# GINE layer, 200,000 edges on one core: all 40 tiles of an iteration gathered by GpSimd, none by TensorE

## The chip, the cores and the metric

The kernel runs on one core of a Trainium2 chip (trn2). The metric is the device time in microseconds (us), as the median of several runs. The profile is of one execution; its span runs from the first to the last instruction.

## What is computed

One message-passing layer over a graph of 6250 nodes and 200,000 edges, all in float32. `src` and `dst` give the two ends of each edge; `dst` is sorted. The reference, cut to what matters:

```python
def layer(x, edge_attr, We, be, W1, b1, W2, b2, gamma, beta, eps, src, dst):   # x 6250x128, edge_attr 200000x64
    msg = relu(x[src] + edge_attr @ We + be)                # 200000 x 128
    aggr = segment_sum(msg, dst, num_segments=6250)
    h = (1.0 + eps) * x + aggr
    h = relu(h @ W1 + b1) @ W2 + b2
    mu, var = mean(h, axis=0), var(h, axis=0)
    h = (h - mu) * rsqrt(var + 1e-5) * gamma + beta
    return relu(h) + x
out = layernorm(x + layer(...), axis=-1)
```

## The kernel before

**Tiling.** A tile is 128 edges, one to a partition. Four tiles make a group (`GROUP = 4`), five groups a part (`SPAN = 5`, 20 tiles), two parts an iteration (`PARTS = 2`, so `SLOTS = 10` groups and 40 tiles). There are 39 iterations (`ITERS`), which is 390 groups or 1560 tiles, and three last tiles that are done apart. Iterations 2 to 36 are a hardware loop on every engine; iterations 0, 1, 37 and 38 are written out (`run`).

**One group `n`.** TensorE computes the edge product `edge_attr @ We + be` of its four tiles into a PSUM bank (`linear`, L851, eight passes for four float32 matmuls). GpSimd fetches the rows `x[src]` from HBM into `xg`, one indirect DMA to a tile (`gather`, L381). VectorE makes a one-hot of the destinations within a window of 64 nodes (`one_hot`, L622), adds `xg` to the edge product (`add_x`, L632), and adds an earlier window's sum into the accumulator `accT` (`add_window`, L672). ScalarE applies the relu (L486). TensorE sums the messages into the window with the one-hot as one operand (`window`, L857).

**The last tile of each part.** In iterations 1 to 37 the 20th tile of each part is not gathered by GpSimd (`special`): there are 74 such tiles. Instead the three bfloat16 parts of x, whose sum is the float32 x, lie in SBUF (`x3`, 49 blocks of 128 nodes). SyncE loads the tile's `src` to all partitions (`load_srcb`, L314), VectorE compares it with the node numbers of 13, 13, 13 and 10 blocks at a time (`select`, L656), TensorE multiplies these one-hots with `x3` in 49 matmuls of 384 columns (`gather` on TensorE, L879), spread over the first four groups of the part, and the three parts of the result are put together by one copy on ScalarE (L484) and three adds on VectorE (L637, L639, L641).

**Making `x3`.** ScalarE's queue loads x by rows (L445, L447) before ScalarE scales xT into `accT` (L451, L453). During iteration 0, ScalarE rounds to bfloat16 (`part`, L476) and VectorE subtracts to get what is left (`remains`, L664).

**What sets the order.** Each engine runs its own program in order, and semaphores join them. GpSimd waits before each group of iteration i for `s_pre` of the same group in iteration i-1, since it writes to the same `xg` slot, and at each part for the indices (`s_idx`). SyncE loads the indices and edge attributes of a part (L308, L309) when the part before that used the same buffers has been gathered (`s_xg`) and its edge products are done (`s_lin`). During iteration 38 the first 12 chunks of the two dense products run between the groups (`early`); the rest, the batch normalization, the transposes and the layer normalization follow after the last group.

Of the kernel before, what the change touches and what calls it, by code (L numbers as in the profile page):

```python
# [5 lines left out]
def gine_layer_kernel(  # L6
# [35 lines left out]
    bf16 = mybir.dt.bfloat16  # L42
# [28 lines left out]
    START = 1  # L71
    PIECE = -(-NBLK // (SPAN - 1))
    PIECES = [(b, min(PIECE, NBLK - b)) for b in range(0, NBLK, PIECE)]
    NQ = len(PIECES)
# [15 lines left out]
    with ctx:  # L90
# [3 lines left out]
        def sem(name):  # L94
            return ctx.enter_context(nc.semaphore(name))
# [26 lines left out]
        x3 = sb("x3", [P, NBLK, 3, HID], bf16)  # L122
        node = sb("node", [P, NBLK], i32)
        srcb = [sb(f"srcb{h}", [P, P], i32) for h in range(PARTS)]
        sel = sb("sel", [P, 2, PIECE, P], bf16)
        got = sb("got", [P, 3, HID])
# [30 lines left out]
        nodes = ps[:, 6, WIN:WIN + NBLK]  # L157
# [7 lines left out]
        s_xrow = sem("s_xrow")  # L165
        s_part = [sem("s_hi"), sem("s_mid")]
        s_rest = [sem("s_rest"), sem("s_least")]
        s_srcb = [sem(f"s_srcb{h}") for h in range(PARTS)]
        s_sel = sem("s_sel")
        s_got = sem("s_got")  # L170
        s_lo = sem("s_lo")
        s_join = sem("s_join")
# [62 lines left out]
        def spans(i):  # L235

            return not isinstance(i, int) or START <= i < ITERS - AHEAD

        def special(i, g):

            return g % SPAN == SPAN - 1 and spans(i)

        def span(i, g):

            return (i - START) * PARTS + g // SPAN

        def gathered(i, g):

            if special(i, g):
                return i * (16 * (GROUP - 1)) + 16 * (GROUP - 1 + START)  # L250
            if g % SPAN == SPAN - 1 and i >= START:
                return (i + 1) * (16 * GROUP) - 16 * (ITERS - AHEAD - START)
            return (i + 1) * (16 * GROUP)

        def before(i, g):

            if isinstance(i, int):
                return gathered(i - 1, g)
            if special(i, g):
                return i * (16 * (GROUP - 1)) + 16 * START  # L260
            return i * (16 * GROUP)

        def run(eng, iteration, between=None):


            for i in range(START + 1):
                iteration(i)
            with eng.Fori(START + 1, ITERS - AHEAD - 1) as i:  # L268
                iteration(i)
            held = between() if between else None  # L270
            for i in range(ITERS - AHEAD - 1, ITERS):
                iteration(i)
            return held
# [32 lines left out]
        def _(sp):  # L306
# [5 lines left out]
            def load_srcb(i, h):  # L312
                tile = (i * PARTS + h) * TILES + (TILES - 1)
                sp.dma_start(srcb[h][:, :], src_row[:, bass.ds(tile * P, P)].partition_broadcast(P))\  # L314
                  .then_inc(s_srcb[h], 16)

# [9 lines left out]
            def iteration(i):  # L326
                if isinstance(i, int) and i == 0:
                    return
                for h in range(PARTS):

                    for g in range(h * SPAN, (h + 1) * SPAN):
                        wait_apart(sp, s_xg[g], before(i, g))
                    wait_apart(sp, s_lin, (i - 1) * SLOTS + (h + 1) * SPAN)
                    load_part(i, h)
                    if spans(i):

                        if not isinstance(i, int) or i > START:
                            wait_apart(sp, s_sel, (span(i - 1, h * SPAN) + 1) * NQ)
                        load_srcb(i, h)
# [32 lines left out]
        def _(pool):  # L372
            pool.memset(ident[:, :], 0.0).then_inc(s_const, 1)
            pool.iota(iota_i[:, :], pattern=[[1, WIN]], base=0, channel_multiplier=0).then_inc(s_const, 1)
            pool.iota(node[:, :], pattern=[[P, NBLK]], base=0, channel_multiplier=1).then_inc(s_const, 1)
            pool.wait_ge(s_const, 3)
# [8 lines left out]
            def iteration(i):  # L385
                for g in range(SLOTS):
# [6 lines left out]
                    for j in range(GROUP - special(i, g)):  # L393
                        gather(g, j, P, idxb[h][:, at + j:at + j + 1], s_xg[g])
# [36 lines left out]
        def _(act):  # L431
# [7 lines left out]
            for j, v in enumerate((b1, b2, gamma, beta)):  # L439
# [29 lines left out]
            def part(q, which):  # L469

                if which:
                    act.wait_ge(s_rest[0], q + 1)
                else:
                    act.wait_ge(s_xrow, 32)
                a, b = PIECES[q][0], sum(PIECES[q])
                act.activation(x3[:, a:b, which, :], xrow[:, a:b, :], ACT.Copy).then_inc(s_part[which], 1)  # L476

            def iteration(i):
                first = isinstance(i, int) and i == 0
                for g in range(SLOTS):  # L480
                    n = i * SLOTS + g
                    if special(i, g):
# [67 lines left out]
        def _(dve):  # L550
# [9 lines left out]
            step(dve.memset(xrow[:, NBLK - 1, :], 0.0))  # L560
# [26 lines left out]
            dve.wait_ge(s_const, 4)  # L587
# [7 lines left out]
            dve.tensor_copy(nodes, node[:, :])  # L595
# [31 lines left out]
            def add_x(i, g, n, first):  # L627

                dve.wait_ge(s_lin, n + 1)
                dve.wait_ge(s_xg[g], gathered(i, g))  # L630
                G = GROUP - special(i, g)
                last = dve.tensor_tensor(msg[:, g % 2, 0:G, :], ps_lin(g % 2)[:, 0:G, :], xg[:, g, 0:G, :], ALU.add)  # L632
                if G < GROUP:

                    k = span(i, g)
                    dve.wait_ge(s_lo, k + 1)
                    dve.tensor_tensor(got[:, 1, :], ps[:, 7, HID:2 * HID], got[:, 0, :], ALU.add).then_inc(s_join, 1)  # L637
                    dve.wait_ge(s_join, k * 2 + 1)
                    dve.tensor_tensor(got[:, 2, :], ps[:, 7, 0:HID], got[:, 1, :], ALU.add).then_inc(s_join, 1)  # L639
                    dve.wait_ge(s_join, k * 2 + 2)  # L640
                    last = dve.tensor_tensor(msg[:, g % 2, G, :], ps_lin(g % 2)[:, G, :], got[:, 2, :], ALU.add)  # L641
                last.then_inc(s_pre, 1)

            def select(i, g):

                q = g % SPAN
                if q >= NQ or not spans(i):
                    return
                h = g // SPAN
                at = span(i, g) * NQ + q  # L650
                if q == 0:
                    dve.wait_ge(s_srcb[h], (i - START) * 16 + 16)
                if not isinstance(at, int) or at >= 2:
                    dve.wait_ge(s_got, at - 1)
                b0, nb = PIECES[q]
                dve.tensor_tensor(sel[:, q % 2, 0:nb, :], srcb[h][:, :].unsqueeze(1).to_broadcast([P, nb, P]),  # L656
                                  nodes[:, b0:b0 + nb].unsqueeze(2).to_broadcast([P, nb, P]), ALU.is_equal)\
                   .then_inc(s_sel, 1)

            def remains(q, which):  # L660
                a, b = PIECES[q][0], sum(PIECES[q])
                dve.wait_ge(s_part[which], q + 1)
                to = xrow[:, a:b, :] if which == 0 else x3[:, a:b, 2, :]
                dve.tensor_tensor(to, xrow[:, a:b, :], x3[:, a:b, which, :], ALU.subtract)\  # L664
                   .then_inc(s_rest[which], 1)
# [9 lines left out]
            def iteration(i):  # L675
                first = isinstance(i, int) and i == 0
                for g in range(SLOTS):
                    n = i * SLOTS + g
                    one_hot(n, g % 2, first and g < 2)
                    if g + 1 < SLOTS:  # L680
                        select(i, g + 1)
                    else:
                        select(i + 1, 0)
# [30 lines left out]
            dve.wait_ge(s_xg[0], gathered(ITERS - 1, 0) + 16 * len(LAST))  # L714
# [116 lines left out]
        def _(pe):  # L831

            pe.wait_ge(s_const, 4)
# [36 lines left out]
            def gather(i, g, q):  # L870

                pe.wait_ge(s_sel, span(i, g) * NQ + (q + 1))
                if q == 0:
                    pe.wait_ge(s_rest[1], NQ)

                    pe.wait_ge(s_pre, i * SLOTS + g)
                b0, nb = PIECES[q]
                for b in range(nb):
# [173 lines left out]
```

## Time and profile before

| | |
|---|---|
| runs | 1920.73, 1918.39, 1921.08 us; median 1920.73 us |
| profiled execution, span | 1919.8 us |
| busy: TensorE, VectorE, ScalarE, GpSimd | 1594.8, 1092.1, 317.4, 1427.4 us |
| granted TensorE clock, mean | 0.861 |
| HBM read, written | 161.77 MB, 3.20 MB (86 GB/s) |

For the profiled execution the trace gives the span alone, 0.9 us under the median of the runs and between the lowest and the median of them. The busy time of an engine counts only its instructions; the time that its sequencer needs between two of them is idle time "until issue". A DMA that GpSimd issues is busy time of GpSimd while its descriptors are made, not while the data move.

### The profile page before, as it was taken

The numbers are of one execution on the slowest core, as the hardware profiler recorded it, in microseconds if no ns is written. First come the engines' busy times: TensorE is split into PE (matmuls) and PEld (weight loads), VectorE is DVE, ScalarE is ACT, GpSimd is POOL, SyncE is SP. The second block draws the span as 40 slices with busy tenths as digits, with TensorE's granted clock in tenths as the row PEclk, the third lists the DMA queues.
The fourth block names the chain that finished last, engine by engine and source line by source line (L and its number), as shares of the span: only waits on it lengthen the run. The fifth ranks groups of instructions, "written<-read, shape, count | busy, mean of one in ns | idle before, by whom it ended". The sixth has DMA issues, their size and how long they took to land.

```text
span 1919.8 us, 32224 instructions
## 1 busy us (share of the span) xinstructions
PE 1594.8 (83%) x10045; PEld 1234.0 (64%) x10045; DVE 1092.1 (57%) x1873; ACT 317.4 (17%) x555; POOL 1427.4 (74%) x1503
## 2 busy tenths in 40 slices
PE   1998888888988888888888898888888888888885
PEld 1876666666766666666666676666666666666664
DVE  3765555555555555555555555555555555555536
ACT  3311111111111111111111111111111111111135
POOL 7777777777777777777777777777777777777773
PEclk9988888888888888888888888888888888888887
DMA  8243333333333333333333333333333333333322
GB/s 228 71 96 85 83 84 83 82 83 83 82 84 82 82 84 82 83 83 82 84 82 82 84 82 83 83 82 84 82 82 84 82 83 83 82 84 83 82 70 75
DMA packets 85729, 165.36 MB, mean 86 GB/s; under 512 B 38885, under 2 KB 55098, under 8 KB 80586
## 3 DMA queue, kind: packets, MB, share of 16 engines
q0 software_dynamic: 47648, 97.65, 19.3%
q1 hardware_dynamic: 35164, 60.87, 14.6%
q10 hardware_dynamic: 2894, 6.57, 1.2%
q8 instruction: 11, 0.18, 0.0%
q14 instruction: 12, 0.10, 0.0%
HBM read 161.77 MB, written 3.20 MB: 86 GB/s over the span
## 4 chain that ended last, share of the span: by engine, by line
POOL 68%; issue 23%; DVE 2%; ACTq 2%; DMA 2%; ACT 1%; POOLq 1%; PE 1%; DVEq 0%
POOL xg L381 68%; DMA xg<-in_x,idxb 2%; ACTq L447 1%; POOLq L228 1%; DVE lnst L797 1%; DVE msg L632 0%; POOLq L229 0%; ACT x L476 0%; ACT accT L451 0%; PE ps L857 0%; ACT xT L453 0%; PE ps L879 0%; POOLq L268 0%; ACT msg L486 0%; PE ps L919 0%
## 5 line engine op out<-in xcount | busy, mean ns | idle before, releaser
L381 POOL DMA_INDIRECT xg<-in_x,idxb x1486 | 1413.0, 951 | 459.7 <-issue 450.1
L879 PE MATMUL ps<-x,sel 128*128 128x384 bf16 x3626 | 766.8, 370 | 64.9 <-DVE msg L641 64.2
L857 PE MATMUL ps<-hot,msg 128*128 128x64 f32 x3126 | 447.2, 291 | 215.9 <-ACT msg L486 206.1
L632 DVE TENSOR_TENSOR msg<-ps,xg 128x512 f32<-128x512 f32 (+1 forms) x390 | 259.0, 664 | 637.4 <-DMA xg<-in_x,idxb 614.6
L879 PEld LDWEIGHTS ps<-x,sel 128*128 128x128 bf16 x3626 | 387.6, 109 | 360.4 <-issue 168.8
L857 PEld LDWEIGHTS ps<-hot,msg 128*128 128x128 f32 x3126 | 441.2, 211 | 264.9 <-ACT msg L486 239.8
L656 DVE TENSOR_TENSOR sel<-srcb,ps 128x1664 bf16<-128x1664 int32 (+1 forms) x296 | 526.7, 1780 | 0.0
L486 ACT ACTIVATE msg<-msg 128x512 f32<-128x512 f32 x390 | 245.5, 630 | 1543.4 <-DVE msg L632 1271.4
L851 PE MATMUL ps<-wea,ea 65*128 65x128 f32 x3126 | 487.5, 305 | 1.3 <-issue 1.3
L851 PEld LDWEIGHTS ps<-wea,ea 65*128 65x128 f32 x3126 | 430.5, 213 | 6.6 <-issue 6.4
L622 DVE TENSOR_TENSOR hot<-rel,ps 128x256 f32<-128x256 f32 x390 | 163.5, 419 | 27.0 <-issue 15.6
L672 DVE TENSOR_TENSOR accT<-accT,ps 128x64 f32 x391 | 86.0, 220 | 110.0 <-issue 89.0
L664 DVE TENSOR_TENSOR iota_all<-iota_all,x 128x1664 f32<-128x1664 f32 (+1 forms) x4 | 7.2, 1792 | 28.3 <-ACT x L476 28.3
L639 DVE TENSOR_TENSOR got<-ps,got 128x128 f32<-128x128 f32 x74 | 21.5, 291 | 2.6
L641 DVE TENSOR_TENSOR msg<-ps,got 128x128 f32<-128x128 f32 x74 | 21.5, 291 | 2.5
L637 DVE TENSOR_TENSOR got<-ps,got 128x128 f32<-128x128 f32 x74 | 20.7, 280 | 0.0
L911 PE MATMUL ps<-accT,w1s 128*128 128x484 f32 (+2 forms) x28 | 16.0, 667 | 5.5 <-ACT iota_all L461 5.0
L484 ACT ACTIVATE got<-ps 128x128 f32<-128x128 f32 x74 | 19.2, 260 | 0.5 <-PE ps L879 0.5
L919 PE MATMUL ps<-iota_all,w2s 128*128 128x484 f32 (+2 forms) x28 | 15.3, 643 | 0.0
L545 ACT ACTIVATE iota_all<-ps,ln 128x128 f32<-128x128 f32 x36 | 13.2, 468 | 0.0
L425 POOL TENSOR_SCALAR accT<-hot_all,bn 128x1024 f32<-128x1024 f32 (+1 forms) x3 | 3.3, 1094 | 12.4 <-DVE bn L787 12.4
L476 ACT ACTIVATE x<-iota_all 128x1664 bf16<-128x1664 f32 (+1 forms) x8 | 11.9, 1493 | 0.0
(85 smaller groups left out, 153.3 us busy)
## 6 DMA issues: line engine op xcount, KB each, us to landing
ea<-in_eat SPq DMA_DIRECT2D x78, 640.0 KB
xg<-in_x,idxb POOLq DMA_INDIRECT x1486, 2.5
srcb<-in_src_row SPq DMA_DIRECT2D x74, 64.0 KB
xT<-in_xt ACTq DMA_DIRECT2D x1, 3125.0 KB, 19.0
out<-iota_all SPq DMA_DIRECT2D x5, 512.0 KB
idxb<-in_src_loop SPq DMA_DIRECT2D x78, 10.0 KB
hot_all<-in_dst_tiles SPq DMA_DIRECT2D x1, 781.0 KB, 4.4
out<-iota_all SPq DMA_DIRECT2D x2, 256.0 KB
```

Source lines behind the costliest of these rows:

```text
L381: pool.indirect_dma_start(out=xg[0:rows, slot, j, :], out_offset=None, in_=x, in_offset=bass.IndirectOffsetOnAxis(ap=index, axis=0)).then_ ...
L486: act.activation(msg[:, g % 2, :, :], msg[:, g % 2, :, :], ACT.Relu).then_inc(s_msg, 1)
L622: dve.tensor_tensor(hot[:, k, :, :], rel[:, bass.ds(t0, GROUP)].unsqueeze(2).to_broadcast([P, GROUP, WIN]), iota.unsqueeze(1).to_broadcast ...
L632: last = dve.tensor_tensor(msg[:, g % 2, 0:G, :], ps_lin(g % 2)[:, 0:G, :], xg[:, g, 0:G, :], ALU.add)
L637: dve.tensor_tensor(got[:, 1, :], ps[:, 7, HID:2 * HID], got[:, 0, :], ALU.add).then_inc(s_join, 1)
L639: dve.tensor_tensor(got[:, 2, :], ps[:, 7, 0:HID], got[:, 1, :], ALU.add).then_inc(s_join, 1)
L641: last = dve.tensor_tensor(msg[:, g % 2, G, :], ps_lin(g % 2)[:, G, :], got[:, 2, :], ALU.add)
L656: dve.tensor_tensor(sel[:, q % 2, 0:nb, :], srcb[h][:, :].unsqueeze(1).to_broadcast([P, nb, P]), nodes[:, b0:b0 + nb].unsqueeze(2).to_broa ...
L672: dve.tensor_tensor(accT[:, bass.ds(at, WIN)], accT[:, bass.ds(at, WIN)], ps_win(k), ALU.add)\
L851: last = pe.matmul(ps_lin(k)[0:r, j, :], ea[h][:, (at + j) * P:(at + j) * P + r], wea[:, :], start=True, stop=True)
L857: last = pe.matmul(ps_win(k), msg[0:r, k, j, :], hot[0:r, k, j, :], start=(j == 0), stop=(j == len(tiles) - 1))
L879: last = pe.matmul(ps[:, 7, 0:3 * HID], sel[:, q % 2, b, :], x3[:, b0 + b, :, :].rearrange("p a h -> p (a h)"), start=(b0 + b == 0), stop= ...
```

## The change

GpSimd gathers all four tiles of every group, in every iteration. The one-hot gather on TensorE with its selects on VectorE, the join of its three parts, the load of x by rows, the split into `x3` and the broadcast loads of `src` are gone, and with them the waits that joined them. Iterations 1 to 37 are now the hardware loop, and only 0 and 38 are written out. The core of the diff:

```diff
@@ def run @@
-            for i in range(START + 1):
-                iteration(i)
-            with eng.Fori(START + 1, ITERS - AHEAD - 1) as i:
+            iteration(0)
+            with eng.Fori(1, ITERS - AHEAD) as i:
                 iteration(i)
             held = between() if between else None
-            for i in range(ITERS - AHEAD - 1, ITERS):
+            for i in range(ITERS - AHEAD, ITERS):
                 iteration(i)
@@ SyncE: iteration @@
                     for g in range(h * SPAN, (h + 1) * SPAN):
-                        wait_apart(sp, s_xg[g], before(i, g))
+                        wait_apart(sp, s_xg[g], i * (16 * GROUP))
                     wait_apart(sp, s_lin, (i - 1) * SLOTS + (h + 1) * SPAN)
                     load_part(i, h)
-                    if spans(i):
-
-                        if not isinstance(i, int) or i > START:
-                            wait_apart(sp, s_sel, (span(i - 1, h * SPAN) + 1) * NQ)
-                        load_srcb(i, h)
@@ GpSimd @@
-            pool.iota(node[:, :], pattern=[[P, NBLK]], base=0, channel_multiplier=1).then_inc(s_const, 1)
-            pool.wait_ge(s_const, 3)
+            pool.wait_ge(s_const, 2)
...
-                    for j in range(GROUP - special(i, g)):
+                    for j in range(GROUP):
                         gather(g, j, P, idxb[h][:, at + j:at + j + 1], s_xg[g])
@@ ScalarE @@
-            whole = N // P
+            act.wait_ge(s_xt, 16)
             act.wait_ge(s_pro, 2)
-            act.dma_start(xrow[:, 0:whole, :], x[0:whole * P, :].rearrange("(b p) h -> p b h", p=P))\
-               .then_inc(s_xrow, 16)
-            act.dma_start(xrow[0:N - whole * P, whole, :], x[whole * P:N, :]).then_inc(s_xrow, 16)
-
-            act.wait_ge(s_xt, 16)
-            act.wait_ge(s_pro, 3)
             act.activation(accT[:, 0:N], xT[:, :], ACT.Copy, scale=eps_plus1).then_inc(s_init, 1)
...
                     n = i * SLOTS + g
-                    if special(i, g):
-                        act.wait_ge(s_got, span(i, g) * NQ + NQ)
-                        act.activation(got[:, 0, :], ps[:, 7, 2 * HID:3 * HID], ACT.Copy).then_inc(s_lo, 1)
                     act.wait_ge(s_pre, n + 1)
                     act.activation(msg[:, g % 2, :, :], msg[:, g % 2, :, :], ACT.Relu).then_inc(s_msg, 1)
-                    if isinstance(i, int) and i == START - 1 and g < 2 * NQ:
-                        part(g // 2, g % 2)
@@ VectorE @@
                 dve.wait_ge(s_lin, n + 1)
-                dve.wait_ge(s_xg[g], gathered(i, g))
-                G = GROUP - special(i, g)
-                last = dve.tensor_tensor(msg[:, g % 2, 0:G, :], ps_lin(g % 2)[:, 0:G, :], xg[:, g, 0:G, :], ALU.add)
...
+                dve.wait_ge(s_xg[g], (i + 1) * (16 * GROUP))
+                dve.tensor_tensor(msg[:, g % 2, :, :], ps_lin(g % 2), xg[:, g, :, :], ALU.add).then_inc(s_pre, 1)
...
                     one_hot(n, g % 2, first and g < 2)
-                    if g + 1 < SLOTS:
-                        select(i, g + 1)
-                    else:
-                        select(i + 1, 0)
                     add_x(i, g, n, first and g < 2)
...
-                    if isinstance(i, int) and i == START - 1:
-                        if g % 2 == 0 and g < 2 * NQ:
-                            remains(g // 2, 0)
-                        if g % 2 and g >= 3:
-                            remains((g - 3) // 2, 1)
@@ TensorE @@
                     linear(h, at, g % 2, ALL)
-                    if spans(i) and g % SPAN < NQ:
-                        gather(i, g, g % SPAN)
```

GpSimd's program in the hardware loop, before, from the second wait of an iteration to the end of its first part and the first group of the next (a row is a run of like instructions; L381 is one gather of a tile, L228 the arithmetic of a wait's value):

```order
L381 DMA xg<-in_x,idxb 128x128 x4
L228 REGISTER_ALU
L381 DMA xg<-in_x,idxb 128x128 x4
L228 REGISTER_ALU
L381 DMA xg<-in_x,idxb 128x128 x4
L228 REGISTER_ALU
L381 DMA xg<-in_x,idxb 128x128 x3
L228 REGISTER_ALU
L381 DMA xg<-in_x,idxb 128x128 x4
```

The same place after the change, where the gather has become L322 and the wait's arithmetic L209:

```order
L322 DMA xg<-in_x,idxb 128x128 x4
L209 REGISTER_ALU
L322 DMA xg<-in_x,idxb 128x128 x4
L209 REGISTER_ALU
L322 DMA xg<-in_x,idxb 128x128 x4
L209 REGISTER_ALU
L322 DMA xg<-in_x,idxb 128x128 x4
L209 REGISTER_ALU
L322 DMA xg<-in_x,idxb 128x128 x4
```

Each part has 20 gathers where it had 19; nothing else moved on this queue in the loop. ScalarE's program from the load of xT to the second relu, before:

```order
L438 DMA xT<-in_xt 128x6250
L440 DMA par<-in_b 128x1 x2
L440 DMA par<-in_gamma 128x1
L440 DMA par<-in_beta 128x1
L441 DMA w1s<-in_w 128x128
L442 DMA w2s<-in_w 128x128
L445 DMA iota_all<-in_x 128x48x128
L447 DMA iota_all<-in_x 106x128
L451 ACTIVATE accT<-xT,bn 128x6250
L453 ACTIVATE xT<-xT 128x6250
L486 ACTIVATE msg<-msg 128x512
L476 ACTIVATE x<-iota_all 128x13x128
```

And after (L386 and L388 are the two passes over xT, L409 is the relu of a group):

```order
L379 DMA xT<-in_xt 128x6250
L381 DMA par<-in_b 128x1 x2
L381 DMA par<-in_gamma 128x1
L381 DMA par<-in_beta 128x1
L382 DMA w1s<-in_w 128x128
L383 DMA w2s<-in_w 128x128
L386 ACTIVATE accT<-xT,bn 128x6250
L388 ACTIVATE xT<-xT 128x6250
L409 ACTIVATE msg<-msg 128x512 x10
```

The two loads of x by rows no longer stand ahead of the two passes over xT, and no rounding to bfloat16 stands between the relus of iteration 0.

## Rows read from the trace of the kernel before

**Rows 1.** The page's chain of work that ended last, shares of the span by engine.

```profile
POOL 68%; issue 23%; DVE 2%; ACTq 2%; DMA 2%; ACT 1%; POOLq 1%; PE 1%; DVEq 0%
```

**Rows 2.** Costliest groups: count, busy us, mean ns, idle before and its releaser.

```profile
L381 POOL DMA_INDIRECT xg<-in_x,idxb x1486 | 1413.0, 951 | 459.7 <-issue 450.1
L879 PE MATMUL ps<-x,sel 128*128 128x384 bf16 x3626 | 766.8, 370 | 64.9 <-DVE msg L641 64.2
L632 DVE TENSOR_TENSOR msg<-ps,xg 128x512 f32<-128x512 f32 (+1 forms) x390 | 259.0, 664 | 637.4 <-DMA xg<-in_x,idxb 614.6
L656 DVE TENSOR_TENSOR sel<-srcb,ps 128x1664 bf16<-128x1664 int32 (+1 forms) x296 | 526.7, 1780 | 0.0
L486 ACT ACTIVATE msg<-msg 128x512 f32<-128x512 f32 x390 | 245.5, 630 | 1543.4 <-DVE msg L632 1271.4
```

**Rows 3.** Waits: engine line, whom for, us in total, times, longest us.

```profile
POOL xg L381 <- issue: 451.0, 1479, 0.3
POOL xg L381 <- DVE msg L632: 8.0, 9, 5.5
```

**Rows 4.** Gathers in a stretch: its length, busy us and count, clock, DMA share.

```profile
151.00:1819.70 1668.70, 1261.77 (x1335) 0.85 0.34 83
```

**Rows 5.** Timeline (start, length, instruction, idle before): first and last of rows 4, a select.

```profile
151.17 0.94 POOL L381 DMA_INDIRECT xg<-in_x,idxb  x1 [0.30 <-DVE msg L632]
...
901.63 1.88 DVE L656 TENSOR_TENSOR sel<-srcb,ps 128x1664 bf16<-128x1664 int32 x1
901.64 0.94 POOL L381 DMA_INDIRECT xg<-in_x,idxb  x1 [0.30 <-issue]
...
1819.66 0.95 POOL L381 DMA_INDIRECT xg<-in_x,idxb  x1 [0.30 <-issue]
```

**Rows 6.** Timeline of the start: first gather, ScalarE and its queue.

```profile
3.42 1.17 POOL L381 DMA_INDIRECT xg<-in_x,idxb  x1 [1.67 <-DMA idxb<-in_src_loop]
...
9.01 26.00 ACTq L447 DMA_DIRECT2D iota_all<-in_x  x1
...
35.12 5.50 ACT L451 ACTIVATE accT<-xT,bn 128x6250 f32<-128x6250 f32 x1 [27.00 <-issue]
...
45.83 0.61 ACT L486 ACTIVATE msg<-msg 128x512 f32<-128x512 f32 x1
```

**Rows 7.** DMA issues of the page: KB each, us to landing.

```profile
xT<-in_xt ACTq DMA_DIRECT2D x1, 3125.0 KB, 19.0
```

**Rows 8.** Timeline 47 to 80 us: gathers beside the split, and the stall.

```profile
48.41 2.25 POOL L381 DMA_INDIRECT xg<-in_x,idxb  x1 [0.30 <-issue]
...
58.80 0.33 SPq L308 DMA_DIRECT2D idxb<-in_src_loop  x1
...
61.21 0.95 POOL L381 DMA_INDIRECT xg<-in_x,idxb  x1 [5.53 <-DVE msg L632]
...
65.68 1.88 DVE L664 TENSOR_TENSOR x<-iota_all,x 128x1664 bf16<-128x1664 f32 x1
65.83 2.56 POOL L381 DMA_INDIRECT xg<-in_x,idxb  x1 [0.30 <-DVE msg L632]
...
79.59 1.26 POOL L381 DMA_INDIRECT xg<-in_x,idxb  x1 [0.30 <-issue]
```

**Rows 9.** Every execution of L381, ns min/median/max, first and last start.

```profile
L381 POOL DMA_INDIRECT xg<-in_x,idxb x1486: 941/947/2557, 3.4 to 1873.5; - x186
```

**Rows 10.** Timeline: the same TensorE work early and in mid-kernel.

```profile
51.50 1.97 PE L857 MATMUL ps<-hot,msg 128*128 128x64 f32 x8 [1.22 <-ACT msg L486]
...
53.26 2.02 PE L851 MATMUL ps<-wea,ea 65*128 65x128 f32 x8
...
905.68 1.11 PE L851 MATMUL ps<-wea,ea 65*128 65x128 f32 x8
```

**Rows 11.** Timeline of the end: iteration 38 and the last gather.

```profile
1855.93 0.69 DVE L632 TENSOR_TENSOR msg<-ps,xg 128x512 f32<-128x512 f32 x1 [1.25 <-DMA xg<-in_x,idxb]
...
1877.22 0.91 POOL L381 DMA_INDIRECT xg<-in_x,idx_last  x1 [0.30 <-issue]
```

More of the change, by code:

```diff
@@ L41, in gine_layer_kernel @@
     i32 = mybir.dt.int32
-    bf16 = mybir.dt.bfloat16
     ALU = mybir.AluOpType
@@ L70, in gine_layer_kernel @@
     GBLK = -(-GROUPS // P)
[L71 to L74, printed above, removed]
     AHEAD = 1
@@ L120, in gine_layer_kernel @@
         b1s, b2s, gms, bts, eps1 = (par[:, j:j + 1] for j in range(5))
[L122 to L126, printed above, removed]
         bnst = sb("bnst", [HID, len(CHUNKS), 6])
@@ L156, in gine_layer_kernel @@
         iota = ps[:, 6, 0:WIN]
-        nodes = ps[:, 6, WIN:WIN + NBLK]
         def ps_lin(k):
@@ L163, in ps_win @@
             return ps[:, 2 + k, 0:WIN]
[L165 to L172, printed above, removed]
         s_const = sem("s_const")
@@ L233, in gine_layer_kernel @@
         LAST_E0 = LASTG * GE
[L235 to L247, printed above, removed]
-            if special(i, g):
[L250 to L261, printed above, removed]
         def run(eng, iteration, between=None):
-            for i in range(START + 1):
-                iteration(i)
-            with eng.Fori(START + 1, ITERS - AHEAD - 1) as i:
+            iteration(0)
+            with eng.Fori(1, ITERS - AHEAD) as i:
                 iteration(i)
             held = between() if between else None
-            for i in range(ITERS - AHEAD - 1, ITERS):
+            for i in range(ITERS - AHEAD, ITERS):
                 iteration(i)
@@ L310, in load_part @@
                   .then_inc(s_ea[h], 16)
[L312 to L315, printed above, removed]
             sp.dma_start(idxb[0][:, :], src_loop[0]).then_inc(s_idx[0], 16)
@@ L467, in second @@
                    .then_inc(s_h2[z], 1)
-            def part(q, which):
-                if which:
-                    act.wait_ge(s_rest[0], q + 1)
-                else:
-                    act.wait_ge(s_xrow, 32)
-                a, b = PIECES[q][0], sum(PIECES[q])
-                act.activation(x3[:, a:b, which, :], xrow[:, a:b, :], ACT.Copy).then_inc(s_part[which], 1)
             def iteration(i):
@@ L481, in iteration @@
                     n = i * SLOTS + g
-                    if special(i, g):
-                        act.wait_ge(s_got, span(i, g) * NQ + NQ)
-                        act.activation(got[:, 0, :], ps[:, 7, 2 * HID:3 * HID], ACT.Copy).then_inc(s_lo, 1)
                     act.wait_ge(s_pre, n + 1)
                     act.activation(msg[:, g % 2, :, :], msg[:, g % 2, :, :], ACT.Relu).then_inc(s_msg, 1)
-                    if isinstance(i, int) and i == START - 1 and g < 2 * NQ:
-                        part(g // 2, g % 2)
                     for c in early(i, g):
@@ L559, in _ @@
             step(dve.memset(epsc[:, 0:1], EPS))
-            step(dve.memset(xrow[:, NBLK - 1, :], 0.0))
             for h in range(2):
@@ L586, in _ @@
             step(last)
-            dve.wait_ge(s_const, 4)
+            dve.wait_ge(s_const, 3)
             for b in range(GBLK):
@@ L594, in _ @@
             dve.tensor_copy(iota, iota_i[:, :])
-            dve.tensor_copy(nodes, node[:, :])
             v = rel[:, 0:LOOPED * GROUP].rearrange("p (g t) -> p g t", t=GROUP)
@@ L629, in add_x @@
                 dve.wait_ge(s_lin, n + 1)
-                dve.wait_ge(s_xg[g], gathered(i, g))
-                G = GROUP - special(i, g)
-                last = dve.tensor_tensor(msg[:, g % 2, 0:G, :], ps_lin(g % 2)[:, 0:G, :], xg[:, g, 0:G, :], ALU.add)
[L633 to L665, printed above, removed]
+                dve.wait_ge(s_xg[g], (i + 1) * (16 * GROUP))
+                dve.tensor_tensor(msg[:, g % 2, :, :], ps_lin(g % 2), xg[:, g, :, :], ALU.add).then_inc(s_pre, 1)
             def add_window(n, k, first=False):
@@ L679, in iteration @@
                     one_hot(n, g % 2, first and g < 2)
-                    if g + 1 < SLOTS:
-                        select(i, g + 1)
-                    else:
-                        select(i + 1, 0)
                     add_x(i, g, n, first and g < 2)
@@ L713, in _ @@
             dve.wait_ge(s_lin, n + 1)
-            dve.wait_ge(s_xg[0], gathered(ITERS - 1, 0) + 16 * len(LAST))
+            dve.wait_ge(s_xg[0], ITERS * (16 * GROUP) + 16 * len(LAST))
             for j, r in LAST:
@@ L831, in _ @@
         def _(pe):
-            pe.wait_ge(s_const, 4)
+            pe.wait_ge(s_const, 3)
             pe.wait_ge(s_tr, 1)
@@ L868, in window_of @@
                 window(k, ALL)
[L870 to L878, printed above, removed]
-                    last = pe.matmul(ps[:, 7, 0:3 * HID], sel[:, q % 2, b, :],
-                                     x3[:, b0 + b, :, :].rearrange("p a h -> p (a h)"),
-                                     start=(b0 + b == 0), stop=(b0 + b == NBLK - 1))
-                last.then_inc(s_got, 1)
             def iteration(i):
```

## The prediction

> **What bounds the kernel now.** I read the chain that ended last first: GpSimd is on 68% of it and the gap between its instructions ("issue") on 23% [rows 1]. So nine tenths of the time is one queue, and the groups say which instruction it is: the indirect gather, 1486 times [rows 2]. The three gathers of the last tiles stand apart from these, 1489 in all. TensorE is busier than GpSimd by its share, so I ask next whether GpSimd ever waits for anyone. Its wait for VectorE is 8.0 us in the whole kernel, 5.5 of it at one place; the rest of its idle time, 451.0 us in 1479 pieces of 0.3, is the constant gap between two gathers [rows 3]. Meanwhile VectorE's add waited 614.6 us for gathered rows [rows 2]. The consumers wait for GpSimd and GpSimd waits for nobody. That is a bound on one engine, whatever the busy shares say.
>
> Its price per tile comes from the steady stretch. There are 1335 gathers in the window from 151.00 to 1819.70 us [rows 4]. The first of them starts at 151.17 and the last at 1819.66 [rows 5], which is 1334 periods: 1668.5 / 1334 = 1.2507 us a gather, of which 1261.77 / 1335 = 0.945 is busy and the rest the gap.
>
> **Is that price changed by what is taken out?** The one thing that could slow a gather from outside is VectorE, so I compare gathers beside a select and beside the split of x. The gather that starts with the 1.88 us select takes 0.94 with the usual gap of 0.30 ahead of it [rows 5]: no effect. The gather at 65.83 starts beside L664 and takes 2.56 [rows 8]. The select reads one operand from SBUF and one from PSUM, L664 both from SBUF. L664 ran eight times and only during the start, so the steady 1.2507 stays. The lowest of all 1486 gathers took 941 ns [rows 9] against the steady mean of 945; were the full 4 ns VectorE's doing, 1563 gathers would win 6 us. I take 0, and keep the 6 as the lower bound.
>
> The Trainium skill ("SBUF — State Buffer", Who interferes with whom) says that a VectorE instruction with two SBUF inputs holds up a GpSimd instruction that reads SBUF, while one with at most one SBUF input does not. The trace agrees on both sides (2.56 against 0.94). The same section infers that a tensor_tensor should leave descriptor making alone, since that needs the write side; here the trace disagrees, and it decides. By that inference the slow gathers would stay, and the sum would be 6 us higher.
>
> **The change, part by part.**
>
> *74 more gathers on GpSimd.* The order of GpSimd's queue shows 20 a part in place of 19, with the same waits between. 74 x 1.2507 = +92.6 us. The extra gathers cannot hide behind anything: they stand in the queue that sets the end. Their waits don't bind either. A group's gathers wait for the add of the same slot ten groups earlier, some 50 us of gathering, and the rows land within a few us of their issue.
>
> *TensorE's 49 matmuls a part and VectorE's selects, 766.8 and 526.7 us busy* [rows 2]. Off the bound, so 0. They took TensorE and VectorE time that lay beside gathers. The join (L484, L637 to L641) delayed one group's relu in five, again while GpSimd went on: 0.
>
> *The load of x by rows.* L447 held ScalarE's queue for 26.00 us, and the pass over xT (L451) could start only at 35.12, just behind it; the first relu came at 45.83 [rows 6]. Now L451 waits for xT itself. Its issue was at 2.66 and it landed 19.0 us later [rows 7], 21.7, perhaps sooner without the other load beside it. The two passes take 35.12 to 45.83, 10.7 us, so the first relu comes at about 32.4, 13.4 us earlier. Whether that is worth anything depends on GpSimd's stall at 61.21: idle for 5.53, of which 0.30 is the usual gap, so 5.23 [rows 8]. The view names VectorE, but the index load L308 was issued at 58.80, and 2.4 us later the gather went on. SyncE was held there by the edge product of the fifth group, which TensorE could do only after the first windows, behind the late relu and the splits. Afterwards: first relu 32.4, then per group a window and an edge product, 1.97 + 2.02 = 4.0 us at the slower pace that TensorE showed in this stretch [rows 10]. The fifth edge product is the third behind the first window, so it ends by 33.0 + 3 x 4.0 = 45, the indices are there at 47.5, and GpSimd needs them at about 54.7. Cover of 7 us, so the stall goes: -5.2. If that cover fails, it costs up to these 5.2 again.
>
> *The split of x.* Six gathers were stretched beside L664, from 48.41 (2.25 us) over 65.83 (2.56) to 79.59 (1.26) [rows 8]; together they lasted 11.92, where six of 0.947 [rows 9] last 5.68: -6.2 us. As a check, the 40 gathers from 3.42 to 61.21 took 57.79 us where 40 x 1.2507 = 50.03; of the 7.76 in excess 5.23 is the stall, 1.30 the stretched gather at 48.41, and 1.23 is left for VectorE's preparations of `rel` and `over`, which stay.
>
> *Broadcast loads of src and the iota of node numbers.* 74 DMAs of SyncE's, whose queue no one waits for in the steady stretch, and 0.2 us ahead of a gather that waited 1.67 for its indices anyway [rows 6]: 0.
>
> *The end.* From the start of the last gather, 1877.22, to the end of the span, 1919.8, is 42.6 us [rows 11]. In iteration 38 the old kernel had no TensorE gather either, and VectorE was back to waiting for rows at 1855.93 [rows 11], so the end starts from the same state: 42.6 again.
>
> **The sum.** 1919.8 + 92.6 - 5.2 - 6.2 = 2001.0 of span. The other way round: first gather 3.42, plus 1.23, plus 1562 x 1.2507 = 1953.6, plus 42.6 gives 2000.9. The profiled span is 0.9 under the median of the runs, and nothing else of that execution's time is shown, so I add 0.9: **2001.8 us**, 4.2% slower. The likeliest case's own range is 1998 to 2006.
>
> **Rivals.**
>
> *A. The start gives nothing back.* The index load could still be late, or the gathers be slowed by VectorE's other work with two SBUF operands. With all of it left, 1920.7 + 92.6 = 2013.3; with the stall alone, 2007.0. For: the cover of 7 us rests on a landing time of xT that I took over. Against: both causes are instructions that the order no longer has.
>
> *B. TensorE turns into the bound.* In mid-kernel the edge products of a group take 1.11 us, and 2.02 early, where no one-hot gathers ran [rows 10], so with little work it probably runs at 1.2 instead of 2.4 GHz (the mean granted clock of the long stretch is 0.85 [rows 4]). If a group's steps then had to follow one another, add 0.66, relu 0.63 [rows 2], window 1.97, edge products 2.02 [rows 10], that makes 5.28 against 4 x 1.2507 = 5.00 of gathering, and 390 x 0.28 = +109, or 2111 us. It decides only if they are serial. They aren't: two PSUM banks and two message buffers let the edge products of the next group run before, and TensorE's own 4.0 us lie under 5.00.
>
> *C. The other side: gathers get cheaper when VectorE falls silent*, by a hold-up that each gather now pays. VectorE is freed of half its busy time, and the period could fall everywhere. To come out level, the 1562 periods must shrink by 81 us, 0.052 each, to 1.199; a quiet gather as fast as that would be the first in the trace, whose minimum of 0.941 [rows 9] with the gap of 0.30 makes 1.24. From there on only a smaller gap could help, and it is 0.30 beside a select and without one [rows 5, 11]. A price of 1.19 would give 1907 us.
>
> *D. The work isn't as much as it seems*: GpSimd has slack in the parts' last groups, where it had three gathers, and the fourth fits in. The time would be 1909 (the start alone). Against it stands that GpSimd shows no wait but 8.0 us [rows 3].
>
> **Chances.** Forecast 0.85, A 0.09 (in part or whole), B 0.02, C 0.02, D 0.02. The range reaches down to the 6 us of the cheapest gather, 1995.5, and up to all of A with the rounding of the tail, 2013.5. Between them lie the forecast and A. A change under 0.2% (3.8 us) can't be told from none here: faster 0.03, same 0.01, slower 0.96.
>
> **What would show it.** Right: 1563 gathers, a steady period of 1.25, GpSimd's wait for others under 3 us, the index load of iteration 1 issued before 50 us, no gather above 1.1 us after 25 us, the last gather starting near 1958 and 42 to 43 us behind it. TensorE's busy time falls by less than the 766.8 us taken out, since its other matmuls slow down; VectorE's wait for rows grows by hundreds of us. Wrong: a period other than 1.25 (C), idle time before a group's first gather in the loop (B), the 41st gather starting after 56 us (A), or a span that grows by less than the number of gathers says (D).

## The result, and the profile after

The changed kernel takes 2000.69 us (median of 4 runs, 2000.34 to 2001.8) where the kernel before took 1919.56 beside it (4 runs): 1.0428 times as long, 95% interval 1.0413 to 1.0443. It is slower by 81.1 us; 81.1 were forecast, and 2001.8 against 2000.69 in all. The profiled execution took 2000.86 us, of which 1999.0 are span, so 1.9 us lie around the span.

The page of the changed kernel: busy us (share of the span) and instructions of each engine, the chain that ended last, and the costliest groups with their idle time before them.

```profile
PE 1474.4 (74%) x6419; PEld 1369.9 (69%) x6419; DVE 543.7 (27%) x1345; ACT 293.9 (15%) x472; POOL 1488.0 (74%) x1576
...
POOL 72%; issue 24%; POOLq 1%; DVE 1%; PE 1%; DMA 0%; ACT 0%; ACTq 0%; DVEq 0%
...
L322 POOL DMA_INDIRECT xg<-in_x,idxb x1560 | 1473.7, 945 | 477.0 <-issue 474.2
L733 PE MATMUL ps<-hot,msg 128*128 128x64 f32 x3126 | 746.4, 419 | 478.8 <-ACT msg L409 467.0
...
L550 DVE TENSOR_TENSOR msg<-ps,xg 128x512 f32<-128x512 f32 x390 | 269.8, 692 | 1303.1 <-DMA xg<-in_x,idxb 1282.8
```

GpSimd and its gaps are 96% of the chain, where they were 91 [rows 1]. VectorE's busy time has halved, and what it no longer works it waits: 1282.8 us for gathered rows instead of 614.6 [rows 2]. TensorE's busy time fell too, by 120 us.

Who waited for whom in the changed kernel (us in total, times, longest us), its gathers in a stretch in mid-kernel, and two gathers of the timeline by which the stretch is counted.

```profile
POOL xg L322 <- issue: 475.1, 1559, 0.3
...
500.00:1500.00 1000.00, 755.88 (x802) 1.00 0.34 79
...
499.61 0.94 POOL L322 DMA_INDIRECT xg<-in_x,idxb  x1 [0.30 <-issue]
...
1499.48 0.94 POOL L322 DMA_INDIRECT xg<-in_x,idxb  x1 [0.30 <-issue]
```

GpSimd waited 475.1 us in its constant gaps, and all but 2.7 us of its idle time before gathers is that. (After the last gather it also waits 12.9 us for the batch normalization, and 12.4 in the kernel before, as part of the end.) The 802 gathers that touch the stretch start from 499.61 to 1499.48, 801 periods: 999.87 / 801 = 1.2483 us each, where the kernel before had 1.2507.

The timeline of the start of the changed kernel, the same events as in [rows 6, 8].

```profile
3.45 1.17 POOL L322 DMA_INDIRECT xg<-in_x,idxb  x1 [1.83 <-DMA idxb<-in_src_loop]
...
17.91 2.11 POOL L322 DMA_INDIRECT xg<-in_x,idxb  x1 [0.30 <-issue]
...
21.20 5.50 ACT L386 ACTIVATE accT<-xT,bn 128x6250 f32<-128x6250 f32 x1 [18.96 <-DMA xT<-in_xt]
...
31.91 1.13 ACT L409 ACTIVATE msg<-msg 128x512 f32<-128x512 f32 x2
...
43.43 0.35 SPq L260 DMA_DIRECT2D idxb<-in_src_loop  x1
...
55.28 0.94 POOL L322 DMA_INDIRECT xg<-in_x,idxb  x1 [0.30 <-issue]
```

ScalarE starts on xT at 21.20 (35.12 before), the first relu comes at 31.91, the indices of iteration 1 are issued at 43.43 instead of 58.80, and the 41st gather, at 55.28, has nothing but the usual gap ahead of it. The gather at 17.91 is stretched to 2.11 by VectorE's subtraction with two SBUF operands in the preparation of `rel`, which both kernels have.

### The profile page after: what moved, and what is told of

It is laid out like the page before. It is cut to its first block, busy times and chain, and to the rows that moved or that the text cites. A ratio compares the mean times of both kernels' runs of the same rounds, so it can differ in the third digit from the quotient of the medians.

```text
span 1999.0 us, 23288 instructions
## 1 busy us (share of the span) xinstructions
PE 1474.4 (74%) x6419; PEld 1369.9 (69%) x6419; DVE 543.7 (27%) x1345; ACT 293.9 (15%) x472; POOL 1488.0 (74%) x1576
## 4 chain that ended last, share of the span: by engine, by line
POOL 72%; issue 24%; POOLq 1%; DVE 1%; PE 1%; DMA 0%; ACT 0%; ACTq 0%; DVEq 0%
POOL xg L322 72%; POOLq L209 1%; PE ps L841 0%; DMA xg<-in_x,idxb 0%; POOLq L210 0%; DVE lnst L673 0%; ACT iota_all L466 0%; POOLq L220 0%; PE ps L733 0%; PE ps L779 0%; DVE ln L694 0%; PE ps L771 0%; DMA idxb<-in_src_loop 0%; DVE ln L684 0%; DVE msg L550 0%
## 5 line engine op out<-in xcount | busy, mean ns | idle before, releaser
L322 POOL DMA_INDIRECT xg<-in_x,idxb x1560 | 1473.7, 945 | 477.0 <-issue 474.2
L733 PE MATMUL ps<-hot,msg 128*128 128x64 f32 x3126 | 746.4, 419 | 478.8 <-ACT msg L409 467.0
L733 PEld LDWEIGHTS ps<-hot,msg 128*128 128x128 f32 x3126 | 691.8, 325 | 566.8 <-ACT msg L409 499.1
L727 PE MATMUL ps<-wea,ea 65*128 65x128 f32 x3126 | 781.1, 431 | 1.3 <-issue 1.3
L727 PEld LDWEIGHTS ps<-wea,ea 65*128 65x128 f32 x3126 | 706.9, 330 | 7.0 <-issue 6.8
L550 DVE TENSOR_TENSOR msg<-ps,xg 128x512 f32<-128x512 f32 x390 | 269.8, 692 | 1303.1 <-DMA xg<-in_x,idxb 1282.8
L409 ACT ACTIVATE msg<-msg 128x512 f32<-128x512 f32 x390 | 245.3, 629 | 1658.4 <-DVE msg L550 1658.4
L366 POOL TENSOR_SCALAR accT<-hot_all,bn 128x1024 f32<-128x1024 f32 (+1 forms) x3 | 3.2, 1080 | 12.9 <-DVE bn L663 12.9
L771 PEld LDWEIGHTS ps<-accT,w1s 128*128 128x128 f32 x28 | 5.3, 229 | 10.7 <-issue 10.7
L841 PE MATMUL ps<-ident,xT 128*128 128x128 f32 (+1 forms) x49 | 8.4, 338 | 4.3 <-ACT iota_all L466 4.3
L673 DVE BATCH_NORM_STATS2 lnst<-ps 128x6 f32<-128x128 f32 (+1 forms) x49 | 10.4, 285 | 2.6 <-PE ps L841 2.6
L396 ACT ACTIVATE iota_all<-ps,par 128x484 f32<-128x484 f32 (+2 forms) x14 | 8.8, 627 | 9.1 <-PE ps L771 9.1
L580 DVE BATCH_NORM_STATS2 bnst<-hot_all 128x6 f32<-128x484 f32 (+2 forms) x14 | 8.5, 618 | 4.0 <-ACT hot_all L401 4.0
```

The costliest lines, as they stand in the source:

```text
L322: pool.indirect_dma_start(out=xg[0:rows, slot, j, :], out_offset=None, in_=x, in_offset=bass.IndirectOffsetOnAxis(ap=index, axis=0)).then_ ...
L550: dve.tensor_tensor(msg[:, g % 2, :, :], ps_lin(g % 2), xg[:, g, :, :], ALU.add).then_inc(s_pre, 1)
L727: last = pe.matmul(ps_lin(k)[0:r, j, :], ea[h][:, (at + j) * P:(at + j) * P + r], wea[:, :], start=True, stop=True)
L733: last = pe.matmul(ps_win(k), msg[0:r, k, j, :], hot[0:r, k, j, :], start=(j == 0), stop=(j == len(tiles) - 1))
L771: pe.matmul(ps[:, bank1(c), 0:w], w1s[:, :], accT[:, c0:c0 + w], start=True, stop=True)\
L841: last = pe.matmul(zt(b, r), of[:, b * P:b * P + r], ident[:, :], is_transpose=True, start=not second and b % 4 == 0, stop=second and (b % ...
```

## The experiments

In all of them the comparison is with the kernel before on the same chip: 1918.1 us beside the first four, 1918.3 beside the one with the indices loaded early, 1918.6 beside the other three. The changed kernel's 2000.69 stands beside 1919.56, so a difference between it and an experiment carries about 1.4 us that belong to the chip or the series. The comments in the code below are added here.

**One part alone: 74 more gathers, and nothing taken out.** In the kernel before:

```diff
         def gathered(i, g):
-            if special(i, g):
-                return i * (16 * (GROUP - 1)) + 16 * (GROUP - 1 + START)
-            ...
             return (i + 1) * (16 * GROUP)
...
-                    for j in range(GROUP - special(i, g)):
+                    for j in range(GROUP):
```

> The kernel before, with one part of the change alone: GpSimd gathers the 20th tile of each part too, and VectorE waits for it, but the one-hot gather, the selects, the split and the loads all stay and their result is the one used. Theory (one queue is the bound, everything taken out was hidden but for the start): 74 gathers at 1.25 us on top of before, 1919.6 + 92.4 = 2012 us, and GpSimd's gathers 1.25 us apart with selects beside them. Rival (GpSimd had slack in the last group of a part, or TensorE and VectorE work shares the bound): either about 1920, or well over 2012 because 40 gathers and 98 one-hot matmuls now add up.

Measured: 2009.24 us, 1.0479 times before (1.0463 to 1.0495), +91.1 where 74 x 1.2483 = 92.4. The gathers alone do it. GpSimd's gathers and two starts in the same stretch of this kernel, which still has its selects:

```profile
500.00:1500.00 1000.00, 755.81 (x801) 0.82 0.34 82
...
500.25 0.95 POOL L375 DMA_INDIRECT xg<-in_x,idxb  x1 [0.30 <-issue]
...
1498.90 0.94 POOL L375 DMA_INDIRECT xg<-in_x,idxb  x1 [0.30 <-issue]
```

801 starts are 800 periods, 998.65 / 800 = 1.2483. TensorE and VectorE carry the whole of their old work and the period is that of the changed kernel to the last digit. So neither slack in GpSimd's short groups (rival D) nor a gain from a quiet VectorE (rival C) shows.

**The changed kernel with 74 gathers less.** It leaves the 20th tile of each part of iterations 1 to 37 ungathered and adds the rows that are in the buffer:

```diff
+        def special(i, g):
+            return g % SPAN == SPAN - 1 and (not isinstance(i, int) or 1 <= i < ITERS - AHEAD)
...
-                    for j in range(GROUP):
+                    for j in range(GROUP - special(i, g)):
```

> The changed kernel, with the 20th tile of each part of iterations 1 to 37 not gathered at all (its old rows are added instead, so this work is left out). Theory: 74 gathers less than the changed kernel, 2000.7 - 92.4 = 1908 us, about 11 under the kernel before, which is what the start costs there. Rival (TensorE's slower clock or the serial steps of a group set the pace of the changed kernel in part): less is saved than 92 us, since the groups of three gathers last only 3.75 us and TensorE needs 4.0 for a group; if it binds in those groups alone, 0.25 us a part or 18 us in all come back, 1926.

Measured: 1907.57 us, 93.1 under the changed kernel, 0.9945 times before (0.993 to 0.9961). The expected 92.4 is there and the 18 us of the rival are not, although a group of three gathers gives TensorE only 3.75 us. GpSimd may run up to ten groups ahead of the adds, so a part counts as a whole, and there TensorE's 5 x 3.99 = 20.0 us lie under 19 x 1.2483 = 23.7. This is also the floor of the old design: the one-hot gather for nothing at all would be worth 10.6 us more than it was.

**The start put back in the changed kernel**, first load and split, then the load alone:

```diff
+            act.wait_ge(s_pro, 2)
+            act.dma_start(xrow[:, 0:whole, :], x[0:whole * P, :].rearrange("(b p) h -> p b h", p=P))\
+               .then_inc(s_xrow, 16)
+            act.dma_start(xrow[0:N - whole * P, whole, :], x[whole * P:N, :]).then_inc(s_xrow, 16)
...
+                    if isinstance(i, int) and i == START - 1 and g < 2 * NQ:   # split_back only
+                        part(g // 2, g % 2)
...
+                        if g % 2 == 0 and g < 2 * NQ:                          # split_back only
+                            remains(g // 2, 0)
...
```

> The changed kernel with the load of x by rows on ScalarE's queue and the split into three bfloat16 parts put back as they were before (nothing uses them). Theory: the start gives back what it gained, 5.2 us of stall before the 41st gather and 6.2 us of stretched gathers, so 2000.7 + 11.4 = 2012 us. Rival (the gain came from somewhere else, such as fewer broadcast loads or a calmer steady stretch): no more than 2 us over the changed kernel.

> The changed kernel with the load of x by rows alone put back on ScalarE's queue, without the split. Theory: ScalarE's pass over xT starts near 35 us again; first relu near 46, the fifth edge product ends near 57, the indices land near 59.5 and GpSimd, which wants them at 54.7, stalls for 4 us; no gather is stretched after 25 us. 2000.7 + 4 = 2005 us. Rival (the stall came from the split that held the groups up, not from the load): under 1 us over the changed kernel.

Measured: 2012.54 us with both (2012 expected) and 2005.42 with the load alone (2005 expected). The load costs 4.7 over the changed kernel, the split another 7.1 (these two ran in the same series). With the load alone, GpSimd in the timeline:

```profile
53.38 0.94 POOL L331 DMA_INDIRECT xg<-in_x,idxb  x1 [0.30 <-issue]
59.70 0.94 POOL L331 DMA_INDIRECT xg<-in_x,idxb  x1 [5.38 <-DMA idxb<-in_src_loop]
60.95 0.94 POOL L331 DMA_INDIRECT xg<-in_x,idxb  x1 [0.31 <-issue]
```

5.08 us of stall, by its right name now, and no stretched gather behind it. With the split too:

```profile
54.84 1.71 POOL L331 DMA_INDIRECT xg<-in_x,idxb  x1 [0.30 <-issue]
61.73 0.94 POOL L331 DMA_INDIRECT xg<-in_x,idxb  x1 [5.19 <-DMA idxb<-in_src_loop]
62.98 1.49 POOL L331 DMA_INDIRECT xg<-in_x,idxb  x1 [0.31 <-issue]
64.78 2.56 POOL L331 DMA_INDIRECT xg<-in_x,idxb  x1 [0.30 <-DVE msg L577]
```

A stall of nearly the same length, and seven stretched gathers, 13.92 us in place of 7 x 0.944 = 6.61, so 7.3 of stretch.

**Node numbers in SBUF.** In the kernel before, the second operand of the selects is moved:

```diff
-        nodes = ps[:, 6, WIN:WIN + NBLK]
+        nodes_t = sb("nodes_t", [P, NBLK])
+        nodes = nodes_t[:, :]
```

> The kernel before, with the node numbers that each select compares with in SBUF instead of PSUM, so that the select has two SBUF inputs; nothing else moves. Theory (two SBUF inputs on VectorE hold GpSimd's gathers back): the eight subtractions of the start cost 6.2 us, 0.8 us each, so 296 selects of the same length cost about 230 us, 2150 us in all, with gathers of 2.5 us beside them. Rival (only the write side matters to descriptor making): 1918 us, gathers of 0.95 us throughout.

Measured: 2181.51 us, 1.1367 times before (1.1349 to 1.1384): +262.9, or 0.89 us to each of the 296 selects. The timeline of this kernel beside two selects:

```profile
999.76 1.88 DVE L657 TENSOR_TENSOR sel<-srcb,nodes_t 128x1664 bf16<-128x1664 int32 x1
...
999.90 2.56 POOL L382 DMA_INDIRECT xg<-in_x,idxb  x1 [0.30 <-issue]
...
1005.55 1.88 DVE L657 TENSOR_TENSOR sel<-srcb,nodes_t 128x1664 bf16<-128x1664 int32 x1
...
1006.50 1.75 POOL L382 DMA_INDIRECT xg<-in_x,idxb  x1 [0.30 <-issue]
```

Against [rows 5] only the home of one operand of 49 numbers has changed. A gather that starts 0.14 us after the select takes 2.56; one that starts 0.95 after it takes 1.75. Both end 0.82 us after the select, so the gather waits for the instruction's end and then does most of its own work. The whole trace agrees: 296 gathers start while a select runs and end 0.8 us after it (one more starts in the same instant as a select and is not held). What the 296 last beyond 0.945 adds up to 263.6 us, which is the whole loss. Gathers already under way when a select starts keep their 0.94 or 0.95. The expectation of 230 us was low because it spread the 6.2 us of the start over eight subtractions, of which only six had met a gather. That two SBUF inputs hold a gather back is what the prediction read off L664.

**x loaded by SyncE.** In the kernel before, the two loads of x by rows move from ScalarE's queue to SyncE's, behind its first loads:

```diff
@@ ScalarE @@
-            act.dma_start(xrow[:, 0:whole, :], x[0:whole * P, :].rearrange("(b p) h -> p b h", p=P))\
-               .then_inc(s_xrow, 16)
-            act.dma_start(xrow[0:N - whole * P, whole, :], x[whole * P:N, :]).then_inc(s_xrow, 16)
@@ SyncE @@
+            sp.wait_ge(s_pro, 2)
+            sp.dma_start(xrow[:, 0:whole, :], x[0:whole * P, :].rearrange("(b p) h -> p b h", p=P))\
+               .then_inc(s_xrow, 16)
+            sp.dma_start(xrow[0:N - whole * P, whole, :], x[whole * P:N, :]).then_inc(s_xrow, 16)
```

> The kernel before, with the load of x by rows issued by SyncE behind its first loads instead of by ScalarE; the one-hot gather and the split stay. Theory: the load no longer holds ScalarE's queue, the pass over xT starts near 21 us and the stall before the 41st gather goes; the gathers beside the split stay stretched. On this chip the kernel before took 1918.1, so 1918.1 - 5.2 = 1913 us, faster than both kernels of the comparison. Rival (the x rows now land too late for the split, so that the relus of iteration 0 wait for them): no gain, 1918 or more.

Measured: 1915.55 us, 0.9982 times before (0.9973 to 0.9991). It gains 3.0 where 5.2 were expected. The timeline has both parts:

```profile
41.39 1.59 ACT L476 ACTIVATE x<-iota_all 128x1664 bf16<-128x1664 f32 x1 [8.50 <-DMA iota_all<-in_x]
...
57.13 0.94 POOL L387 DMA_INDIRECT xg<-in_x,idxb  x1 [0.30 <-DMA idxb<-in_src_loop]
58.38 2.20 POOL L387 DMA_INDIRECT xg<-in_x,idxb  x1 [0.30 <-issue]
60.88 2.56 POOL L387 DMA_INDIRECT xg<-in_x,idxb  x1 [0.31 <-DVE msg L632]
```

The stall is gone: the 41st gather, the one at 58.38, needs the new indices and starts after the usual gap. But eight gathers are now stretched instead of six, 16.67 us in place of 8 x 0.944 = 7.55, so 9.1 of stretch where there were 6.2. In the kernel before, two subtractions of 1.9 us started at 54.95 and 57.82, beside the last gather before the stall and in the stall, which ends at 61.21 [rows 8], and they cost nothing. -5.2 + 2.9 = -2.3, against 3.0 measured. The rival was right that the x rows hold ScalarE up, to 41.39 us, but nothing waits long enough for that to matter.

**The indices loaded early.** In the kernel before, SyncE loads a part's indices before it waits for the edge products:

```diff
             def load_part(i, h):
-                sp.dma_start(idxb[h][:, :], src_loop[PARTS * i + h]).then_inc(s_idx[h], 16)
...
+            sp.dma_start(idxb[1][:, :], src_loop[1]).then_inc(s_idx[1], 16)
             load_part(0, 1)
...
+                    sp.dma_start(idxb[h][:, :], src_loop[PARTS * i + h]).then_inc(s_idx[h], 16)
                     wait_apart(sp, s_lin, (i - 1) * SLOTS + (h + 1) * SPAN)
                     load_part(i, h)
```

> The kernel before, with the indices of a part loaded as soon as the gathers that used the buffer are done; only the load of the edge attributes still waits for the edge products. Nothing of the load of x or the split moves. Theory (the stall before the 41st gather is SyncE's load of the indices, held behind the fifth edge product): the 41st gather starts at once, 5.2 us earlier, but the subtractions of the split that ran during the stall now meet gathers, which in the kernel with x loaded by SyncE cost 2.9 us; so 1918.6 - 5.2 + 2.9 = 1916.3 us. Rival (GpSimd waited for VectorE, as the wait view names it): the stall stays at 5 us, 1918.6.

Measured: 1915.85 us, 0.9987 times before (0.9978 to 0.9996), 2.5 less on medians where 2.3 were expected. It moves neither the load of x nor the split, and the 41st gather has only the usual gap ahead of it:

```profile
55.06 0.94 POOL L382 DMA_INDIRECT xg<-in_x,idxb  x1 [0.30 <-issue]
```

So the stall is the index load and not the add that the wait view names [rows 3]. Part is given back in the same way as above: eight gathers are stretched by 8.3 us in all, where there were 6.2.

**The subtractions cut up**, on top of x loaded by SyncE:

```diff
-                dve.tensor_tensor(to, xrow[:, a:b, :], x3[:, a:b, which, :], ALU.subtract)\
-                   .then_inc(s_rest[which], 1)
+                for c in range(b - a):
+                    last = dve.tensor_tensor(to[:, c, :], xrow[:, a + c, :], x3[:, a + c, which, :], ALU.subtract)
+                last.then_inc(s_rest[which], 1)
```

> As x_from_sp, and each subtraction of the split is cut into one instruction to a block of 128 columns (13, 13, 13 and 10 in place of one). Theory (an instruction with both inputs in SBUF holds a gather back until it ends): a gather waits for 0.2 us at a time at most, so most of the 6.2 us of stretching goes and the time is near 1908 us. Rival (the hold-up goes with the total time of such instructions, since the next one takes the port at once): the stretching stays 6 us or grows with the longer subtraction, 1913 us or more.

Measured: 1915.34 us, 0.9977 times before (0.9968 to 0.9986), the same as without the cut. The expected 1908 did not come. Two trains of 13 pieces and the gathers beside them, from the timelines of VectorE and GpSimd, in order of time:

```profile
59.85 2.72 DVE L665 TENSOR_TENSOR iota_all<-iota_all,x 128x128 f32<-128x128 f32 x13 [2.05 <-ACT x L476]
60.37 1.00 POOL L387 DMA_INDIRECT xg<-in_x,idxb  x1 [0.30 <-issue]
61.67 1.71 POOL L387 DMA_INDIRECT xg<-in_x,idxb  x1 [0.30 <-issue]
63.55 2.71 DVE L665 TENSOR_TENSOR x<-iota_all,x 128x128 bf16<-128x128 f32 x13
63.69 3.38 POOL L387 DMA_INDIRECT xg<-in_x,idxb  x1 [0.30 <-DVE msg L632]
```

The gather at 63.69 waits 3.38 - 0.94 = 2.4 us beside pieces that start 0.2 us apart, and ends 0.81 us after the last of them: the train holds it like one long instruction. But the gather at 60.37 runs through in 1.00, in the middle of its train. Of the gathers that start within a train of this kernel seven ran at 0.94 to 1.08 us and five ended 0.8 us after the train; beside the uncut subtractions all eight were held. What lets some in stays open. Five gathers are stretched noticeably after the start of the split, by 6.5 us instead of 9.1, but the 41st now waits 1.1 us for its indices. The 1.5 us left as a gain would be within the interval. Cutting the instruction up is therefore no cure here.

## Why the prediction was right, point by point

- *What bounds the kernel.* Right. Ninety-six per cent of the new chain is the queue that was named, and the added gathers by themselves (+91.1) and the missing ones (-93.1) are worth their period within 2 us. One reading was too wide: GpSimd's 8.0 us for VectorE are its waits before gathers, not those of the whole kernel, which has 12.4 more after the last gather. They lie in the 42.6 us of the end and change no term.
- *The period stays.* Right within 0.2%: 1.2483 against 1.2507. I had kept 4 ns a gather as the most that VectorE's silence could bring. Of these 2.4 came, and the kernel with its selects left in shows that they did not come from there: it runs at 1.2483 too. The pace differs from one profiled execution to the next, whatever the kernel. The kernel with the subtractions cut up ran on the same chip and in the same series as the one with x loaded by SyncE, and their profiles have 1.2509 and 1.2484:

```profile
500.00:1500.00 1000.00, 756.36 (x800) 0.85 0.35 83
...
499.70 0.95 POOL L387 DMA_INDIRECT xg<-in_x,idxb  x1 [0.30 <-issue]
...
1499.14 0.95 POOL L387 DMA_INDIRECT xg<-in_x,idxb  x1 [0.30 <-issue]
```

  These are 799 periods in 999.44 us, cut up; the other has 801 in 999.93. Why an execution has the one or the other stays open. In the sum the difference is worth 1562 x 0.0024 = 3.7 us, the largest of the three things by which the sum was off.
- *Everything taken from TensorE and VectorE costs nothing.* Right for the steady stretch: the first experiment keeps all of it and has the same period. Its span is 8.2 us over that of the changed kernel, 10.7 more up to the last gather, all of it in the start, and 2.4 less in the end. So the work taken out gave nothing back, and the end became a little longer without it.
- *The start gives back 5.2 + 6.2 us.* Right in sum, 11.8 by the experiment that puts both back. The single causes are shown: the load of x makes the stall (4.7), the split the stretch (7.1). They are not independent, though: taking the stall away alone gives 2.5 to 3.0, since the stall had sheltered two of the subtractions. The prediction's sum was right because the change removed both.
- *The end stays at 42.6.* Off by 1.3. From the start of the last gather, 1955.07, to 1999.0 are 43.9 us. Part of it shows in the transposes, of which TensorE did 16 from 1982 on at half the pace of those before:

```profile
1978.20 1.04 PE L841 MATMUL ps<-ident,accT 128*128 128x128 f32 x8
1982.08 1.97 PE L841 MATMUL ps<-ident,xT 128*128 128x128 f32 x8 [2.84 <-ACT iota_all L466]
```

  It is hardly chance. The end lasts 43.5 to 44.2 us in the four kernels without the one-hot gather (the changed one, with fewer gathers, with load and split back, with the load back) and 41.4 to 42.6 in the six with it. The slow matmuls fall in different places of it, so the cause is not shown further than this. The forecast took the end as unchanged, and that cost it the 1.3.
- *The sum.* Span forecast 2000.9, measured 1999.0: -3.7 for the period, +1.3 for the end, and +0.5 for gathers stretched by VectorE's preparations (1.8 in place of 1.23, above all the one of 2.11 us at 17.91), which happened to meet gathers at another moment. The total came nearer than the span by luck: 0.9 us was added for what lies around the span, from an execution whose own time was not known, and it was 1.9. Of the signs that were named, the last gather starts at 1955.07 and not near 1958, and the end is 43.9 and not 42 to 43; the others came.
- *TensorE slows down but does not bind (rival B).* Right. In mid-kernel the windows and edge products of nearly every group now run at the slower pace that [rows 10] showed for the start:

```profile
946.79 1.97 PE L733 MATMUL ps<-hot,msg 128*128 128x64 f32 x8 [0.63 <-ACT msg L409]
...
948.55 2.02 PE L727 MATMUL ps<-wea,ea 65*128 65x128 f32 x8
```

TensorE's busy time falls only by 120 us, 1594.8 to 1474.4, although 766.8 were taken out. 3.99 us a group stay under 5.00.

## What to carry to other kernels

Ask who never waits. TensorE had the larger busy share, but GpSimd had idled 10 us for others between its gathers in 1920, and so its queue set the time: each tile moved off it was worth its period of 1.25 us, however clumsy the work that replaced it. When the bound is one queue, costs in its shade (21 us of TensorE and 14 of VectorE per iteration) are nearly free, and the only real costs are where the replacement touches that queue: a load it waits for, an SBUF operand that locks it out. And a stall may shelter something; before counting its removal in full, look at what runs during it.

## What the runs showed of the hardware

- An indirect DMA on GpSimd that starts while a VectorE instruction with both inputs in SBUF runs ends 0.82 us after that instruction (2.56 and 1.75 us instead of 0.94). One already under way keeps its 0.94, and the same instruction with one input in PSUM holds nothing back (0.94 [rows 5]). Moving 49 numbers a partition from PSUM to SBUF cost 13.7% of the whole kernel. This agrees with the Trainium skill ("SBUF — State Buffer", Who interferes with whom) on two SBUF inputs; its inference that a tensor_tensor spares descriptor making does not hold for this gather, which reads its indices from SBUF.
- Back-to-back short instructions of that kind can hold a gather through the whole train, 3.38 us in one case, but seven gathers slipped through at 0.94 to 1.08 and five did not.
- The granted clock of TensorE's rows was 1.00 in the stretch of the changed kernel in which a window took 1.97 us and the edge products 2.02, and 0.85 in the kernel before [rows 4], where the edge products took 1.11 [rows 10]. So the granted clock alone doesn't say how fast the matmuls run: the durations of equal groups do.
